# Values of an attention projected pair by pair, and both heads of a pair taken over one query half at a time

## What was changed

Values are projected per pair: a unit (`v_unit`) now gives the values of one pair (128 columns) for four blocks of 128 rows, by 32 matmuls of 128 columns instead of eight of 512. Their weights come with the pair's query and key weights in one load, and `V` is held for two pairs instead of for all. In the first sequence three value units, two query units and the four key units stand ahead of the first pair; in the second, two query units and four key units. The other value units and the two late query units of the first pair (`lead`) are put into the first pair itself, at a pace given by marks. In each pair both heads go over the first query half, then both over the second. VectorE evicts all value units but the first three, where ScalarE took the first half before. The buffers get regions of their own, so that the loads of `xt` and the negated weights (`negw`) come earlier.

```diff
...
-VW = NP * VD
+VW = 2 * VD
...
-    def v_unit(s, half, tb):
-        return [("v", s, half, tb, c) for c in range(CK)] + [("vev", s, half, tb)]
+    def v_unit(s, j, g):
+        return [("v", s, j, g, m) for m in range(8)] + [("vev", s, j, g)]
...
     def pv(s, n, turns):
         j, i = n // 64, n % 64
-        key = (s, j, i // 32, i // 16 % 2, i % 16)
+        key = (s, j, i // 16 % 2, i // 32, i % 16)
...
@@ -104,12 +104,12 @@
             put(st)
 
         for j in range(NP):
-            fills = []
+            fills = list(lead) if j == 0 else []
             if j + 1 < NP:
                 for u in range(8):
                     fills += qk_unit(s, j + 1, u // 4, u % 4)
-                    if j < 4 and u % 2:
-                        fills += v_unit(s, 1, 4 * j + u // 2)
+                    if u % 2:
+                        fills += v_unit(s, j + 1, u // 2)
 
             k = 0
             while k < len(fills):
...
             side = {}
-            if j == 0:
-                side.setdefault(0, []).append(("ld_wv", s, 1))
             if j + 2 < NP:
                 side.setdefault(0, []).append(("ld_wqk", s, j + 2))
-            if j == 0:
-                side.setdefault(0, []).append(("ones1", s))
...
             if j == NP - 1:
                 side.setdefault(0, []).extend([("ld_w1", s), ("ld_wo", s), ("ld_gw1", s)])
+                side.setdefault(40, []).append(("negw", s))
...
             mm = [k for k, st in enumerate(fills) if st[0] in ("qk", "v")]
             total, given, pos, held = len(mm), 0, 0, []
+            marks = [(-1, 0)] + (pace if j == 0 else []) + [(59, total)]
             for i in range(64):
                 n = j * 64 + i
-                o.add("score", s, j, i // 32, i // 16 % 2, i % 16)
+                o.add("score", s, j, i // 16 % 2, i // 32, i % 16)
...
-                target = min(total, -(-total * (i + 1) // 60))
+                target = total
+                for (i0, n0), (i1, n1) in zip(marks, marks[1:]):
+                    if i0 < i <= i1:
+                        target = n0 - (n0 - n1) * (i - i0) // (i1 - i0)
...
     for s in range(BATCH):
-        o.add("ld_wv", s, 0)
...
             o.add("stat", 0, 1)
             o.add("stat", 0, 2)
-            values, late = list(range(TB)), []
-
-            def value_unit(t):
-                if values and values[0] < t:
-                    for st in v_unit(s, 0, values.pop(0)):
-                        put(st)
-                    return True
-
+            late = []
+            units = {4: (1, 0), 5: (0, 0), 6: (2, 0), 8: (1, 1), 9: (0, 1), 10: (2, 1), 12: (1, 2), 13: (2, 2)}
             for t in range(TB):
                 if t + 6 < TB:
                     o.add("ldx0", t + 6, bank=f"l{t % 6}")
@@ -224,55 +218,42 @@
                     o.add("stat", 0, t + 3)
                 for r in {8: (0, 1), 9: (2,), 10: (3,)}.get(t, ()):
                     o.add("ktab", s, 0, r)
-
-                if t in (4, 5, 8, 9, 12):
-                    for st in qk_unit(s, 0, 1 - t % 4, t // 4 - 1):
+                if t in units:
+                    w, ch = units[t]
+                    for st in v_unit(s, 0, ch) if w == 2 else qk_unit(s, 0, w, ch):
                         if st[0] == "rope":
                             late.append(st)
                         else:
                             put(st)
-                if t % 4 > 1 or t < 4 or t == 13:
-                    value_unit(t)
-                if t in (5, 9, 10, 14):
-                    value_unit(t)
                 if t in (11, 14):
                     o.add(*late.pop())
-            for w, ch in ((1, 3), (0, 2), (0, 3)):
-                for st in qk_unit(s, 0, w, ch):
-                    put(st)
-                value_unit(TB)
-            while value_unit(TB):
-                pass
+            for st in qk_unit(s, 0, 1, 3):
+                put(st)
+            lead = v_unit(s, 0, 3) + qk_unit(s, 0, 0, 2) + qk_unit(s, 0, 0, 3)
+            pace = [(9, 8), (25, 24)]
             o.add("ld_wqk", s, 1)
             o.add("ld_small")
         else:
             o.add("ld_tabs", s)
             late = []
-            for u in range(8):
-                for st in qk_unit(s, 0, u // 4, u % 4):
+            for n, (w, ch) in enumerate(((0, 0), (0, 1), (1, 0), (1, 1), (1, 2), (1, 3))):
+                for st in qk_unit(s, 0, w, ch):
                     if st[0] == "rope":
                         late.append(st)
                     else:
                         put(st)
-                if 2 <= u < 6:
-                    o.add("ktab", s, 0, u - 2)
-                if u >= 2:
-                    for st in v_unit(s, 0, u - 2):
-                        put(st)
-                if u % 2 == 0 and late:
-                    o.add(*late.pop())
-            for tb in range(6, TB):
-                for st in v_unit(s, 0, tb):
-                    put(st)
-                if tb == 6:
-                    o.add(*late.pop())
-        attention(s)
+                if n < 4:
+                    o.add("ktab", s, 0, n)
+                if n in (2, 4):
+                    o.add(*late.pop(0))
+            o.add(*late.pop(0))
+            lead = [st for g in range(4) for st in v_unit(s, 0, g)] + qk_unit(s, 0, 0, 2) + qk_unit(s, 0, 0, 3)
+            pace = [(1, 8), (13, 32), (27, 48)]
+        attention(s, lead, pace)
         for b in range(2):
             o.add("ldx", s, b, bank=f"x{b}")
         if s == 0:
             o.add("ldu", 0, 1, bank="u0")
-        o.add("negw", s)
-
         def unit(kind, q, ob):
             o.add(kind, s, q, ob, bank=o.wbank())
...
@@ -446,16 +426,16 @@
 
     K = 1024
     xn = R("xn", "xn", 0, CK * S, BF16)
-    ai = [R(f"ai{j}", "ai" if j < 4 else "v0", (j % 4) * 4 * K, S, BF16) for j in range(NP)]
-    V = [R("V0", "v0", 0, TB * VW, BF16), R("V1", "v1", 0, TB * VW, BF16)]
-    lx = [R(f"lx{i}", "v1", i * 4 * K, DM, F32) for i in range(6)]
-    xt = [R(f"xt{i}", "v1", i * 8 * K, DM, F32) for i in range(2)]
-    yt = [R(f"yt{i}", "v1", i * 8 * K + 4 * K, DM, F32) for i in range(2)]
-    nw1 = R("nw1", "v1", 16 * K, 4 * DM, BF16)
+    ai = [R(f"ai{j}", "ai", j * 4 * K, S, BF16) for j in range(NP)]
+    V = [R(f"V{p}", "v", p * 2 * TB * VW, TB * VW, BF16) for p in range(2)]
+    lx = [R(f"lx{i}", "lx", i * 4 * K, DM, F32) for i in range(6)]
...
             elif kind == "v":
-                s, half, tb, c = key
-                bank, n = at("v", s, half, tb, 0)
-                if c == 0:
-                    if tb == 0:
-                        pe.wait_ge(sem["wv_ld"], 16 * nth("ld_wv", s, half))
-                    if half == 0:
-                        b, k = at("lntr", s, tb)
-                        pe.wait_ge(sem[f"{b}_free"], k)
+                s, j, g, m = key
+                bank, n = at("v", s, j, g, 0)
+                if m == 0:
+                    pe.wait_ge(sem[f"wqk_ld{j % 2}"], 16 * (s * 4 + j // 2 + 1))
+                    if j == 0:
+                        for tb in (4 * g + 2, 4 * g + 3):
+                            b, k = at("lntr", s, tb)
+                            pe.wait_ge(sem[f"{b}_free"], k)
                     free(bank, n)
-                mm = pe.matmul(pw(bank)[:], xn[:, c * S + tb * 128:c * S + (tb + 1) * 128], wvt[:, c * 512:(c + 1) * 512],
-                               start=(c == 0), stop=(c == CK - 1))
-                if c == CK - 1:
+                b, tb = m // 2, 4 * g + m // 2
+                for c in range(4 * (m % 2), 4 * (m % 2) + 4):
+                    mm = pe.matmul(pw(bank)[:, b * 128:(b + 1) * 128], xn[:, c * S + tb * 128:c * S + (tb + 1) * 128],
+                                   wqk[j % 2][:, (2 * CK + c) * 128:(2 * CK + c + 1) * 128], start=(c == 0), stop=(c == CK - 1))
+                if m == 7:
                     mm.then_inc(sem[f"{bank}_full"], 1)
             elif kind == "qk":
...
                 n = nth("pv", *key)
                 pe.wait_ge(sem["exp_done"], n)
-                if blk == 0 and hh == 0 and sq == 0 and j % 4 == 0:
-                    pe.wait_ge(sem["ones_done"], 2 * s + 1 + j // 4)
-                if hh == 0 and sq == 0 and j in (0, 4):
-                    b, k = v_bank[(s, j // 4, blk)]
+                if blk == 0 and hh == 0 and sq == 0 and j == 0:
+                    pe.wait_ge(sem["ones_done"], s + 1)
+                if hh == 0 and sq == 0 and blk % 4 == 0:
+                    b, k = at("v", s, j, blk // 4, 0)
                     pe.wait_ge(sem[f"{b}_free"], k)
                 _, use = at("pvstart", s, j, hh, sq)
-                at_v = blk * VW + (j % 4 * 2 + hh) * VD
+                at_v = blk * VW + hh * VD
                 for m in range(2):
                     if blk == 0:
                         free(f"pv{m}", use if m == 0 else use + pv1_off[s])
 
                     for t in range(4):
```

(85 more changed lines are left out.)

## The computation

```python
xn = layernorm(x)                                  # x: 16 x 2048 x 1024
# attention, 16 heads of D = 64
q, k, v = heads(xn @ wq.T), heads(xn @ wk.T), heads(xn @ wv.T)
freqs = pos[:, None] * inv_freqs[None, :]
q_mag, k_mag = softplus(q), softplus(k)
q_embed = interleave(q_mag * cos(freqs), q_mag * sin(freqs))          # 128 wide
k_embed = interleave(k_mag * cos(freqs + bias), k_mag * sin(freqs + bias))
attn = softmax(q_embed @ k_embed.T / sqrt(D))
a = (attn @ v) @ wo.T
# coupling network, three cycles: 1024 -> 1024 -> 512 -> 256 -> 1, gelu between
out = xn
for _ in range(3):
    tf = sigmoid(mlp(out))
    out = out + (0.1 + ar * (0.7 * gf + 0.3 * tf - 0.5) * 2) * twist(out)
return x + a + out
```

## Baseline

| | before |
|---|---|
| time, median of 3 runs | 1927.34 us (1927.2 to 1941.93) |
| profiled execution, its own time | 1925.84 us |
| span of its slowest core | 1923.8 us (cores: 1916.6 to 1923.8) |
| TensorE (PE) busy | 1721.5 us, 89% |
| ScalarE (ACT) busy | 1504.3 us, 78% |
| VectorE (DVE) busy | 762.2 us, 40% |
| exponential of a score tile (L775), x1024 | 1024 ns each, 1001.2 us |
| exponential of a projected unit (L754), x128 | 593 ns each |
| logarithm of a projected unit (L764), x128 | 634 ns each |
| value matmuls (L526), x512 | 142.3 us busy |
| weight load ahead of a matmul of `pv` (L577) | 97 ns each |

### Its profile

The page is one execution under the profiler, slowest core; times in us unless marked ns, Lnnn a source line. Parts: engine busy times, 40 slices in busy tenths (PEclk is TensorE's granted clock), DMA queues, the critical chain, the costliest instruction groups (busy, mean ns, idle before and its releaser), DMA issues.

```text
span 1923.8 us, 41796 instructions; the slowest of 8 cores (1916.6 to 1923.8 us)
## 1 busy us (share of the span) xinstructions
PE 1721.5 (89%) x15156; PEld 908.2 (47%) x15156; DVE 762.2 (40%) x1381; ACT 1504.3 (78%) x1936; POOL 18.9 (1%) x38
## 2 busy tenths in 40 slices
PE   5899999998888998999799999999898899899995
PEld 3455555544445543444345555555445464343442
DVE  6534355444321034445462344344332202235454
ACT  5699999999999755555457999999999994554643
POOL 0000000000000000000000000000000000000000
PEclk9999999999999999999899999999999999999998
DMA  9300011111008101222521000000000250011212
GB/s 251 60 2 13 13 34 35 45 34 45 2 2 154 34 23 44 95 81 78 142 99 34 13 2 13 13 2 12 12 2 2 58 98 23 1 44 55 72 61 98
DMA packets 21794, 91.46 MB, mean 48 GB/s; under 512 B 2656, under 2 KB 2912, under 8 KB 20064
## 3 DMA queue, kind: packets, MB, share of 16 engines
q1 hardware_dynamic: 17280, 65.07, 10.2%
q0 software_dynamic: 4320, 23.73, 7.6%
HBM read 95.73 MB, written 16.78 MB: 58 GB/s over the span
## 4 chain that ended last, share of the span: by engine, by line
PE 54%; ACT 24%; issue 10%; DVE 9%; DMA 2%; ACTq 1%; DVEq 0%; SPq 0%
ACT pt L775 17%; PE ps_s L558 15%; PE ps_w L654 8%; PE ps_w L540 7%; PE ps_pv L577 6%; PE ps_w L639 6%; PE ps_w L526 4%; PE ps_s L696 3%; ACT mag L764 2%; PE ps_w L666 2%; ACT etmp L754 1%; DMA lx<-x 1%; DVE yt L1091 1%; PE ps_w L605 1%; DMA ut<-x 1%
## 5 line engine op out<-in xcount | busy, mean ns | idle before, releaser
L775 ACT ACTIVATE pt<-ps_s 128x1024 bf16<-128x1024 f32 x1024 | 1001.2, 1024 | 35.3 <-PE ps_s L558 20.2
L558 PE MATMUL ps_s<-qe,ke 128*128 128x512 bf16 x2048 | 607.3, 377 | 84.7 <-ACT pt L775 73.7
L577 PEld LDWEIGHTS ps_pv<-V,pt 128*128 128x128 bf16 x8192 | 382.9, 97 | 249.5 <-issue 10.5
L577 PE MATMUL ps_pv<-V,pt 128*128 128x65 bf16 x8192 | 415.0, 193 | 3.5 <-ACT pt L775 1.5
L540 PE MATMUL ps_w<-xn,wqk 128*128 128x512 bf16 x1024 | 319.4, 380 | 5.6 <-ACT etmp L754 4.6
L558 PEld LDWEIGHTS ps_s<-qe,ke 128*128 128x128 bf16 x2048 | 155.0, 97 | 246.0 <-issue 192.7
L814 ACT ACTIVATE h<-ps_w,sm 128x512 bf16<-128x512 f32 x144 | 98.7, 687 | 174.5 <-PE ps_w L654 97.1
L639 PE MATMUL ps_w<-xn,w1t 128*128 128x512 bf16 x768 | 181.6, 379 | 11.5 <-ACT ub L799 8.1
L938 DVE TENSOR_TENSOR ke<-mag,TcK 64x1024 bf16<-64x1024 bf16 x64 | 43.8, 685 | 250.3 <-ACT mag L764 249.7
L526 PE MATMUL ps_w<-wvt,xn 128*128 128x512 bf16 x512 | 142.3, 385 | 0.2 <-DMA wvt<-wv 0.2
L696 PE MATMUL ps_s<-woT,ai 128*128 128x512 bf16 x512 | 120.3, 387 | 16.0 <-DVE yt L1100 16.0
(11 more groups left out here) (131 smaller groups left out, 1346.5 us busy)
## 6 DMA issues: line engine op xcount, KB each, us to landing
ut<-x SPq DMA_DIRECT2D x32, 512.0 KB, 3.8
xt<-x SPq DMA_DIRECT2D x32, 512.0 KB, 3.9
out<-yt SPq DMA_DIRECT2D x32, 512.0 KB, 3.4
lx<-x SPq DMA_DIRECT2D x16, 512.0 KB, 7.9
wqk<-wqk POOLq DMA_DIRECT2D x16, 512.0 KB, 5.7
wvt<-wv POOLq DMA_DIRECT2D x4, 1024.0 KB, 10.4
w1t<-cnw POOLq DMA_DIRECT2D x2, 2048.0 KB, 20.1
gw<-gcw SPq DMA_DIRECT2D x2, 2048.0 KB, 21.8
```

Source lines behind the costliest of these rows:

```text
L558: mm = pe.matmul(ps_s[blk % 2][:, m * 512:(m + 1) * 512], ke[j % 2][hh][:, blk * 128:(blk + 1) * 128], qe[j % 2][hh][:, q0:q0 + 512], star ...
L577: mm = pe.matmul(ps_pv[m][:, t * (D + 1):(t + 1) * (D + 1)], pt[(n - 1) % 3][:, (4 * m + t) * 128:(4 * m + t + 1) * 128], V[j // 4][:, at_ ...
L775: act.activation(pt[(n - 1) % 3][:], ps_s[blk % 2][:], AF.Exp, bias=-8.0, scale=0.125).then_inc(sem["exp_done"], 1)
```

## A guess before measuring

ScalarE was taken to bound the kernel within a pair, TensorE ahead of the pairs. 22 us saved less 10 given back made 12 net: 1915 us, range 1902 to 1931.

## Timing with the edit

The edit hardly moved the run time (+0.33%).

The changed kernel takes 1934.49 us (median of 22 runs) against 1927.19 us for the kernel before, measured with it: the ratio is 1.0033, 95% interval 1.0021 to 1.0044. It is 6 to 7 us slower; 12 us faster was forecast. In some executions of either kernel half of the chip's cores show a lower granted clock and a longer time; the ratios here leave these executions out, the medians count them, and without them the changed kernel's median is 1933.13 us. The profiled execution took 1932.69 us, and its slowest core's span is 1931.1 us.

A forecast was written before the change was run, and what follows sets the result against it.

The forecast's parts named there:

- What leaves the stretch ahead of the pairs: Before each sequence's first scores: less work there saves 6 us in the first and 16 us in the second.
- What moving the rest into the first pair costs: First pairs: two query units cost 2.4 us of ScalarE per sequence; four value units cost 2 us more in the second.
- What ends the work ahead of the pair: Second sequence's prologue: VectorE is last, its tables and rotations ending at 1008.4; scores start near 1007 instead of 1023.3.
- Values in pairs 5 to 7: Pairs 5 to 7: 6.9 us of value matmuls each, costing about 0.5 us each, 3 us in all.
- Head order: Inside each pair: the changed order of the heads costs or saves nothing.
- Narrow matmuls: Value units: 2048 matmuls of 128 columns replace 512 of 512; 32 take 1.8 us, what a unit took before.
- the feared way to slower: Value units: weight loads of 97 ns paid in full add 88 us of TensorE, time near 1945 us; slower 0.07.
- Earlier loads: Loads moved earlier: they save or cost nothing.

## Looking back

### Why the prediction was wrong

The forecast was 1915 us, 12 us faster; the changed kernel took 1934.5, 7 us slower. The main cause of the measured outcome is the part that put the first pair's remaining values and its late queries inside that pair. With that part undone (these units ahead of the pair again, the first pair's values evicted by ScalarE) and everything else of the change kept, the kernel took 1916.0 us: its ratio to the kernel before was 0.9955 (interval 0.9938 to 0.9971) where the changed kernel has 1.0033, so that part costs 0.78%, 15 us, and turns a gain of 0.45% into a loss.

- **What leaves the stretch ahead of the pairs: right in the sum, by two errors of opposite sign.** Forecast 6 us in the first sequence and 16 in the second; measured 10.4 and 14.0. In the first sequence the forecast counted 8 us from the last transposes to the first score, and it took 8.7; but it left these transposes at 64.7 us, and with fewer value units ahead of them they started at 60.4. In the second, six units instead of 24 are left, and VectorE's tables and rotations are last there, as forecast. Their end in the kernel before was read as 1008.4 us, one pair of instructions too early; it is 1009.8.
- **What moving the rest into the first pair costs: the step that failed.** The forecast charged 2.4 us for the query units of one sequence and 4.4 us for those and the values of the other. It measured 8.3 and 12.2 us. A query unit was charged its 1.2 us on ScalarE alone, and its eight matmuls, 1.73 us on TensorE, were put at nothing. For the second sequence the forecast had TensorE at some 75 us, which fits a pair with value units, 68.3 us, and four more of them, 6.9; the two query units make it 78.6, and TensorE was busy 78.9 of the pair's 84.2 us, ScalarE 73.1. So TensorE's work alone was longer than the 76.4 us that the forecast allowed for this pair (72.0 and 4.4), and TensorE, not ScalarE, bounded it. In the first sequence the same count gives TensorE 73.4 us; it was busy 76.0 of 80.4 us, ScalarE 71.4.
- **What came on top, in the first pairs.** In the first sequence TensorE waited 2.70 us for a value eviction behind a rotation on VectorE and then ran for a few microseconds at half its clock: steps 33 to 40 of 64 took 15.3 us there. With the fills spread evenly over the pair the stall was gone, these steps took 10.3 us and the pair 76.5 instead of 80.4; all other steps together took 1.1 us more. In the second sequence the even spread took off only 0.9 us. Both first pairs also begin after a wait of TensorE, with a granted clock of 0.51 and 0.77 over the first 6 us: their first four steps took 5.5 and 6.9 us, against 3.9 and 4.1 in the kernel before, and in the second sequence TensorE waits 2.2 us in all for value evictions inside the pair. How the growth divides between these waits, the clock and TensorE's total was not measured apart.
- **What ends the work ahead of the pair: seen, and not used.** The forecast named VectorE as last ahead of the second sequence's pairs. It follows that TensorE has empty time there, so work taken out of that stretch beyond VectorE's end wins nothing. The trace has it at 17.3 us of waiting, and 4.8 us in the first sequence. With the units put back into these waits, the first score started at 69.3 us instead of 69.1 in the first sequence, and 27.6 us after the network instead of 29.5 in the second. Of the value units that left this stretch, those of the other pairs (12 of 16 per sequence) stayed out in that faster kernel, and the first pair's own four cost nothing ahead of it.
- **Values in pairs 5 to 7: right in kind, too small.** 3 us were charged in all, 0.5 us a pair, from two stretches of 73 and 72 us that were cut by time and not at the pairs. Pair by pair the kernel before takes 73.2 us (pair 4, with value units) and 71.3 (pair 5, without) in the first sequence, 72.6 and 71.5 in the second. These pairs grew by 10.3 us; with their value units left out they lost 8.6 us of it. That a pair grows before TensorE's total reaches its length is measured: pair 6 of the first sequence grew by 2.3 us while TensorE was busy 68.7 of 74.1 us. The likely reason, for which no run was made, is that only two score tiles are buffered, so that a step in which TensorE needs more than ScalarE is not made up for in the next.
- **Head order: wrong.** Nothing was forecast; put alone into the kernel before it costs 0.28% (interval 0.17 to 0.39%), about 5 us: 0.2 us in each of pairs 1 to 4 and nearly 0.5 in each of pairs 5 to 7. Both engines wait more for each other; the instruction behind it stays open. So the kernel with the first pair's part undone still carries this cost.
- **Narrow matmuls: right, and the feared way to slower did not come.** 128 matmuls of 128 columns in a row ran from 984.25 to 991.40 us, 55.9 ns each, so 32 take 1.79 us where eight of 512 columns take 1.73. The 97 ns weight loads are hidden. Pairs 2 to 4, which held as many value units before, grew by 0.35 us each, and 0.25 of it is head order, as the kernel before with that order alone shows. The Trainium skill ("TensorE: Matmul & The Clock Gate", Back-to-back issue gap) has a sustained roofline of about 81 ns for 128 columns and 131 ns for 512, and a formula N/2.4 + 2.5 for an isolated gap; here the formula's values, 55.8 and 215.8 ns, are what sustained streams run at, and the measurement decides.
- **Earlier loads: not isolated.** On the slowest core the first sequence's coupling network took 325.0 us in the changed kernel and 328.7 in the kernel before (medians of the eight cores: 323.4 and 327.6), and it was between 3.5 and 5.4 us shorter in all kernels with the new buffers, while the kernel before with head order alone has it at 327.3. The second network was 2.1 us longer, but within the kernel before alone it varies from 329.9 to 333.4 us between cores. No run took the loads alone.

Of the 19 us between forecast and measurement, the first pairs account for 13.7 (20.5 against 6.8) and pairs 5 to 7 for 7.3 (10.3 against 3). The small rest of opposite signs is in the stretches ahead, pairs 2 to 4 and the networks.

### What to carry to other kernels

Before moving work off a stretch, find the engine that ends the stretch last, and stop taking work out where its end is reached: what lies in another engine's wait is free there, and here it cost 15 us where it went. Before putting work into a pipelined loop, add up each moved unit on every engine that it uses: here two query units were charged on ScalarE, and it was TensorE that had no room for them. And take the larger total as a lower bound only: in pair 6 the time grew with 5 us of TensorE's still free, and one wait for an eviction, with the lower clock behind it, made eight steps 5 us longer. Measure stages between the same two instructions in both cases, not in windows cut by time.

### What the runs showed of the hardware that was not expected

After a wait, TensorE's matmuls ran at half rate for some microseconds: the first score matmuls of the changed kernel came after 4.84 us of idling, and in the 6 us that followed the granted clock was 0.51, which is the 1.2 GHz level; with those units in that wait it was 1.00 in the same stretch, the 2.4 GHz level. Busy times, granted clock, DMA share and GB/s in these 6 us, changed kernel and then the one with the units ahead:

```profile
69.10:75.10 6.00, 5.99 (x41) 3.74 (x42) 0.00 (x0) 3.62 (x4) 0.00 (x0) 0.51 0.01 3
```

```profile
69.30:75.30 6.00, 5.14 (x45) 2.67 (x44) 4.12 (x6) 5.44 (x7) 0.54 (x1) 1.00 0.65 94
```

Even a wait of 2.70 us inside the first pair of the first sequence, in the changed kernel, for a value eviction queued behind a rotation on VectorE, was followed by matmuls of twice the duration:

```profile
111.64 0.81 PE L523 MATMUL ps_w<-xn,wqk 128*128 128x512 bf16 x3 [2.70 <-DVE V L909]
112.29 0.46 PE L560 MATMUL ps_pv<-V,pt 128*128 128x65 bf16 x8
112.55 1.04 PE L541 MATMUL ps_s<-qe,ke 128*128 128x512 bf16 x2
...
113.85 1.04 PE L523 MATMUL ps_w<-xn,wqk 128*128 128x512 bf16 x2
114.68 1.06 PE L541 MATMUL ps_s<-qe,ke 128*128 128x512 bf16 x2
```

Two matmuls of 512 columns last 1.04 us there and 0.59 us elsewhere in the pair. The Trainium skill ("TensorE: Matmul & The Clock Gate", Part 1) describes such a gate, 1.2 GHz when cold and 2.4 GHz when warm; the two levels agree with this trace.
